# Cross-attention and expert layer on one core: x and the queries prepared in four blocks, with the first block, the mask and the keys of the first batch ahead in the queues

## The chip, the core and the metric

The kernel runs on one core of a Trainium2 chip. The metric is the device time of one execution in microseconds, taken as the median of several runs. The core has four compute engines, which the rows call PE (TensorE, matmul), DVE (VectorE), ACT (ScalarE) and POOL (GpSimd), and SP (SyncE), which here only issues transfers (DMAs). Sixteen DMA engines carry all transfers.

## The reference, cut to what matters

There are 32 batches of 56 query rows of width 256, and each batch attends to 1500 context rows, with 16 query heads over 4 key and value groups.

```
x = x + attention(layernorm(x), ctx, ctx, mask, Wq, Wk, Wv, Wo)
x = x + experts(layernorm(x), gate_w, wg, wu, wd, sg, su, sd)

attention:  Q = q @ Wq / sqrt(16);  K = ctx @ Wk;  V = ctx @ Wv
            scores = Q K^T + slope_h * (k - q);  masked;  softmax;  @ V;  @ Wo
experts:    32 experts, the best 6 by sigmoid score, silu(x wg) * (x wu) @ wd, plus a shared one
```

## The kernel before, in words

The program is written for each engine as a list of instructions in a fixed order; engines and transfers meet at semaphores. There are three stages: a preparation, a loop over the 32 batches, and the output projection with the expert layer. The change lies in the preparation and in the first batches.

**Queries.** All 1792 query rows (`T`) are loaded as 14 tiles of 128 (`x_nat` into `xnat`, which lies in the tile `attn`), normalized on DVE (`layer_norm`: statistics L923 and L926, the square root on ACT, scaling L937), turned by PE in seven pairs (`turn`, L414) and copied back by ACT (L699). PE then makes the queries (L525) in eight pieces of 448 columns (`BLK`): two halves `m` of the heads, four blocks `t` of rows. Each piece is copied twice by ACT (L705, L710) and cut by DVE into three bf16 parts that sum to the f32 value (L947, L949, L951, semaphore `q_cut`). The parts go to DRAM (`q_parts`, L372) and come back as the tile `qst` with heads along the free axis (L377): six bands of 16 partitions hold the parts in the pattern 0, 0, 0, 1, 1, 2, so each half is one write and six reads. Constant rows for the position term and the mask (`c_qrows`, 13 partitions) complete `qst`. For a batch b, POOL's `take_q(b, p)` (L802) multiplies its 56 columns of `qst` by `alive` (whether the batch has an unmasked key) into `qs`.

**Keys and values.** For each batch SP loads the context (`kvin`, 1500 KB). PE projects it in three thirds (`project`, L470), ACT copies the result twice (L689, L690), POOL cuts the keys into three bf16 parts (L824, L827, L830, semaphore `k_cut`), and SP writes the parts to DRAM (`k_parts`, L347) and reads them back as `kst` in bands (three DMAs at L351, and the mask row at L354). PE also turns the values (`turn_v`, L479). Batch b+2's keys are made while batch b is attended to. `kst` has two buffers, one for even and one for odd batches.

**A batch.** The row maximum comes first: 24 units per batch (`unit`, L458 on PE, then a maximum on DVE, L1003), then `turn_max`. Then come the scores again with the maximum folded in (L425), the exponential on ACT (L672) and the values (L439). The table `ORDER` fixes in which order PE, ACT and DVE take these steps: `u.n` is a unit of batch b+1, `st.n` and `pv.n` belong to batch b, `kv.t.h` and `vt.t` are projections and turns of batch b+2. `part(b, ...)` plays the table once, with the kinds left out that its flags leave out. `first_batch` is `part(-2)`, the keys of batch 0; `over_batches` then plays batch -1 (the units of batch 0, the keys of batch 1), batch 0 and so on.

**SP's list.** SP issues all transfers in one queue, in program order, and waits there for semaphores. So a DMA stands behind every wait that is written ahead of it. The mask is prepared on DVE (L911 to L917), its two results go to DRAM at L328 and L329, and SP waits for both at L330 before it goes on to `alive` and to the keys of batch 0.

## Time and profile before

| | us |
|---|---|
| median of three runs | 1344.1 (1342.27 to 1345.73) |
| the profiled execution's own time | 1344.83 |
| its span in the trace | 1343.3 |
| PE busy | 1227.2 (91% of the span) |
| DVE busy | 1006.7 (75%) |
| ACT busy | 639.3 (48%) |
| POOL busy | 614.9 (46%) |

The shares of busy time are means over three unlike stages. What happens in the preparation has to be read from its own stretch of the trace, roughly the first 136 us. The time outside the span is 1.5 us.

### The profile page before, as it was taken

The page shows a single profiled execution, that of the slowest core. Times are in us where ns is not written, and L with a number is a line of the kernel's source. Part 1 is how long each engine was busy: PE and PEld are TensorE (multiplying, and loading weights), DVE is VectorE, ACT ScalarE, POOL GpSimd, SP SyncE. Part 2 cuts the span into 40 slices and gives each one's busy share as a digit, 9 for nine tenths or more (in the row PEclk, how much of TensorE's full clock was granted, in tenths as well). Part 3 has the DMA queues.
Part 4 walks back from the last instruction along what each step waited for, and adds up shares of the span by engine and source line. Part 5 has one row for each costly group of instructions (what it writes and reads, how often), then busy time and mean ns, then how long its engine had stood idle before and what let it go on. Part 6 is the DMA issues. An engine that isn't in the chain of part 4 may idle for free.

```text
span 1343.3 us, 26594 instructions
## 1 busy us (share of the span) xinstructions
PE 1227.2 (91%) x8644; PEld 830.6 (62%) x8644; DVE 1006.7 (75%) x1835; ACT 639.3 (48%) x1084; POOL 614.9 (46%) x557
## 2 busy tenths in 40 slices
PE   3704999999999999999999999787999999999997
PEld 1301555555555555555555555456888888888886
DVE  5304688888888888888888888467777778788776
ACT  1400566666666666666666666434333333333332
POOL 2111345454545454554545453015555555555554
PEclk9755899999999999999999999996999999999999
DMA  7696154545455454545454545800000000000000
GB/s 209 167 143 136 42 162 130 164 126 146 137 138 154 126 161 127 158 129 160 129 163 125 152 131 142 349 16 0 1 0 15 1 1 14 0 0 0 14 0 14
DMA packets 80198, 133.72 MB, mean 100 GB/s; under 512 B 9694, under 2 KB 68862, under 8 KB 79359
## 3 DMA queue, kind: packets, MB, share of 16 engines
q1 hardware_dynamic: 80164, 133.28, 36.2%
q8 instruction: 20, 0.33, 0.1%
q14 instruction: 14, 0.11, 0.0%
HBM read 110.12 MB, written 23.12 MB: 99 GB/s over the span
## 4 chain that ended last, share of the span: by engine, by line
PE 80%; DVE 8%; DMA 6%; issue 2%; SPq 1%; ACT 1%; POOL 1%; DVEq 0%; POOLq 0%; ACTq 0%
PE stp L634 18%; PE sbk L458 14%; PE obk L439 11%; PE stp L425 10%; PE misc L470 10%; PE obk L620 5%; PE misc L620 5%; PE misc L479 3%; DVE maxp L1003 3%; PE stp L540 2%; DMA q_parts<-attn 2%; DMA qst<-q_parts 2%; DMA alive_row<-some 2%; PE sbk L637 2%; PE sbk L488 1%
## 5 line engine op out<-in xcount | busy, mean ns | idle before, releaser
L1003 DVE TENSOR_REDUCE maxp<-sbk 112x1 f32<-112x512 f32 (+1 forms) x768 | 491.3, 672 | 150.1 <-PE sbk L458 147.3
L672 ACT ACTIVATE probs<-stp 128x896 f32<-128x896 f32 (+1 forms) x384 | 337.6, 915 | 73.4 <-PE stp L425 71.1
L458 PE MATMUL sbk<-kst,qs 109*112 109x512 bf16 (+1 forms) x768 | 284.2, 393 | 52.4 <-POOL qs L802 43.9
L824 POOL TENSOR_TENSOR kres<-kvf,kparts 64x512 f32<-64x512 f32 (+1 forms) x96 | 108.8, 1133 | 404.1 <-ACT kvf L690 404.1
L634 PE MATMUL stp<-x2parts,wgup 128*128 (+1 forms) x1248 | 275.1, 369 | 0.7 <-issue 0.7
L634 PEld LDWEIGHTS stp<-x2parts,wgup 128*128 128x128 f32 x1248 | 235.6, 189 | 22.8 <-issue 1.0
L868 POOL TENSOR_TENSOR wgup<-wmoe,wgup 128x512 fp32r<-128x512 f32 x106 | 136.9, 1292 | 195.4 <-ACT wgup L749 195.4
L458 PEld LDWEIGHTS sbk<-kst,qs 109*112 109x112 bf16 x768 | 94.7, 130 | 193.8 <-DVE maxp L1003 117.9
L470 PE MATMUL misc<-kvin,wkv 128*128 128x512 f32 (+1 forms) x384 | 199.6, 604 | 15.6 <-DMA kvin<-ctx_tr 13.2
L425 PE MATMUL stp<-qb,kst 109*128 109x224 bf16 (+1 forms) x1536 | 205.1, 259 | 2.1 <-ACT probs L672 2.1
L425 PEld LDWEIGHTS stp<-qb,kst 109*128 109x128 bf16 (+1 forms) x1536 | 147.2, 100 | 71.7 <-issue 38.3
L439 PE MATMUL obk<-probs,vaug 128*32 128x224 f32 (+1 forms) x3072 | 188.1, 359 | 0.1
L779 ACT ACTIVATE silu<-stp 128x448 f32<-128x448 f32 x104 | 56.7, 545 | 267.8 <-PE sbk L637 267.8
L689 ACT CAST kparts<-misc 64x512 bf16<-64x512 f32 (+1 forms) x96 | 54.6, 569 | 199.9 <-PE misc L470 107.4
L1093 DVE TENSOR_TENSOR gated<-silu,stp 128x448 f32<-128x448 f32 x104 | 64.6, 621 | 81.2 <-ACT silu L779 81.2
L439 PEld LDWEIGHTS obk<-probs,vaug 128*32 128x32 f32 (+1 forms) x3072 | 79.1, 109 | 69.5 <-issue 29.6
L830 POOL TENSOR_TENSOR kparts<-kres,kparts 64x512 bf16<-64x512 f32 (+1 forms) x96 | 108.5, 1130 | 7.5
L1104 DVE TENSOR_TENSOR hidp<-hid,hidp 128x448 fp32r<-128x448 f32 x104 | 107.0, 1029 | 3.6
L827 POOL TENSOR_TENSOR kparts<-kvf,kparts 64x512 bf16<-64x512 f32 (+1 forms) x96 | 108.5, 1130 | 0.0
L620 PE MATMUL obk<-hidp,wdp 128*128 128x448 f32 x312 | 97.4, 420 | 6.4 <-DVE resid L1084 3.6
L873 POOL TENSOR_TENSOR wdp<-wmoe,wdp 128x256 fp32r<-128x256 f32 x104 | 92.4, 888 | 0.0
L470 PEld LDWEIGHTS misc<-kvin,wkv 128*128 128x128 f32 x384 | 71.5, 194 | 30.7 <-issue 17.4
(117 smaller groups left out, 1182.1 us busy)
## 6 DMA issues: line engine op xcount, KB each, us to landing
kvin<-ctx_tr SPq DMA_DIRECT2D x33, 1500.0 KB, 6.3
kst<-k_parts SPq DMA_DIRECT2D x64, 192.0 KB
k_parts<-kparts SPq DMA_DIRECT2D x64, 128.0 KB, 2.5
kst<-k_parts SPq DMA_DIRECT2D x64, 128.0 KB
kst<-k_parts SPq DMA_DIRECT2D x32, 178.5 KB
qst<-q_parts SPq DMA_DIRECT2D x12, 448.0 KB, 14.6
wmoe<-w_moe SPq DMA_DIRECT2D x2, 2688.0 KB, 20.6
wmoe<-w_moe SPq DMA_DIRECT2D x2, 2304.0 KB, 14.1
```

What stands on the lines that cost most here:

```text
L425: mm = pe.matmul(stp[c % 2][0:ks, g // 2, (g % 2) * 224:(g % 2) * 224 + 224], kst[p][:, g, k0:k0 + ks], qb[p][:, g * 224:g * 224 + 224], s ...
L439: mm = pe.matmul(obk[32 * g:32 * g + 32, 0:224], vaug[p][0:ks, c, g, :], probs[c % NPROB][0:ks, g * 224:g * 224 + 224], start=(c == 0), st ...
L458: pe.matmul(sbk[u % 2][0:TQ, 0:ks], qs[n][:, q * TQ:q * TQ + TQ], kst[n][:, q // 2, k0:k0 + ks], start=True, stop=True).then_inc(s_ready, 1)
L470: mm = pe.matmul(misc[:, 0:ks], wkv[:, h, :], kvin[p][:, h, k0:k0 + ks], start=(h == 0), stop=(h == 1))
L620: mm = pe.matmul([obk, misc][h][:, 0:BLK], wdp[k % 2][a][:, h, :], hidp[k % 2][z][:, :], start=(k == 0 and n == 0), stop=(k == NH - 1 and ...
L634: pe.matmul(stp[k % 2][:, o, 0:BLK], wgup[k % 2][a][:, 2 * o + h, :], x2p[z][:, h, bass.ds(t * BLK, BLK)], start=(h == 0 and n == 0), stop ...
L672: nc.scalar.activation(probs[c % NPROB][0:ks, :].rearrange("k (a n) -> k a n", a=2), stp[c % 2][0:ks, :, 0:448], ACT.Exp).then_inc(exp_don ...
L824: nc.gpsimd.tensor_tensor(kres[:, 0:ts], kvf[n][0:64, 0:ts], kparts[n][:, 0, 0:ts], ALU.subtract).then_inc(k_cut, 1)
L827: nc.gpsimd.tensor_tensor(kparts[n][:, 1, 0:ts], kvf[n][0:64, 0:ts], kparts[n][:, 0, 0:ts], ALU.subtract).then_inc(k_cut, 1)
L830: nc.gpsimd.tensor_tensor(kparts[n][:, 2, 0:ts], kres[:, 0:ts], kparts[n][:, 1, 0:ts], ALU.subtract).then_inc(k_cut, 1)
L868: nc.gpsimd.tensor_tensor(wgup[k % 2][1][:, :, :], wmoe[:, k, 0:4, :], wgup[k % 2][0][:, :, :], ALU.subtract).then_inc(gu_cut[1], 1)
L1003: nc.vector.tensor_reduce(maxp[:, q, t:t + 1], sbk[w[1] % 2][0:TQ, 0:THIRD[t][1]], AX_X, ALU.max).then_inc(max_done, 1)
```

## The change

It does six things.

1. x is loaded and normalized in four groups of tiles (`XGROUP`), each with a semaphore of its own, and the queries are made block by block: both halves of the heads of rows 0 to 447 (batches 0 to 7) first. The list of each engine interleaves this with the keys of batch 0 (the new functions `queries`, `keys`, `turns`, `take_kv`, `root_x`, `take_x`, `take_q` on ACT, `norm_x`, `cut_q`).
2. A block of queries goes to DRAM already repeated for the six bands (three writes), and is read back by two DMAs of 96 partitions (`send_q`). SP sends block 0 between the first and the second third of batch 0's keys, and blocks 1, 2 and 3 ahead of batch 1's keys.
3. `c_qrows` is loaded in two pieces, `c_krows` for batch 1 has its own semaphore (`rows1_in`), and `wo`, `gate` and the second context go later in the queue.
4. The mask's two writes are issued by ACT.
5. The units of batch 0 and the keys of batch 1, two plays of `ORDER` before, are one.
6. POOL takes the queries of batches 0 and 1 when block 0 is there, and waits for the other blocks before batch 2.

```diff
 THIRD = [(0, 512), (512, 512), (1024, NK - 1024)]
...
         kres = sb("kres", [64, 512], F32, att)
@@ -141,6 +140,8 @@
...
         qf = [sb(f"qf{p}", [128, BLK], F32, att) for p in range(2)]
...
         small_in = sem("small_in")
@@ -220,7 +219,10 @@
         q_out = sem("q_out")
         q_cut = sem("q_cut")
         qw_done = sem("qw_done")
...
         def over_batches(eng, part):
-            part(-1, -1, 1, kv=True, turn=True)
-            part(-1, -1, 1, nxt=True)
...
+                a, z = XGROUP[g]
+                sync.dma_start(xnat[:, a:z, :], x_nat[a * 128:z * 128].rearrange("(n p) d -> p n d", p=128)) \
+                    .then_inc(x_in[g], 16)
+
+            def load_rows(t0, t1, landed):
+                sync.dma_start(qst[EXTRA:ROWS, :, t0:t1], c_qrows[:, :, t0:t1]).then_inc(landed, 16)
+
             sync.dma_start(maskin, mask).then_inc(mask_in, 16)
-            sync.dma_start(xnat, x_nat.rearrange("(n p) d -> p n d", p=128)).then_inc(x_in, 16)
+            load_x(0)
             sync.dma_start(ident[:, :], c_ident).then_inc(wkv_in, 16)
             sync.dma_start(wkv[:, :, :], w_kv.rearrange("(h p) n -> p h n", p=128)).then_inc(wkv_in, 16)
             load_kvin(0)
             sync.dma_start(wq[:, :, :], w_q.rearrange("(h p) n -> p h n", p=128)).then_inc(wq_in, 16)
+            load_x(1)
             sync.dma_start(kst[0][EXTRA:MASKROW, :, :], c_krows).then_inc(rows_in, 16)
-            load_kvin(1)
-            sync.dma_start(qst[EXTRA:ROWS, :, :], c_qrows).then_inc(rows_in, 16)
-            for dst, src in [(identb[:, :], c_identb), (wo[:, :, :], w_o),
-                             (gate[:, :, :], gate_w.rearrange("(h p) n -> p h n", p=128))]:
-                sync.dma_start(dst, src).then_inc(small_in, 16)
-
-            sync.wait_ge(mask_cut, 3)
-            sync.dma_start(mask_bias, maskb).then_inc(mask_out, 16)
-            sync.dma_start(alive_row, some[:, :]).then_inc(mask_out, 16)
+            load_rows(0, BLK, rows_in)
+            load_x(2)
+            load_x(3)
+            sync.dma_start(identb[:, :], c_identb).then_inc(identb_in, 16)
+
             sync.wait_ge(mask_out, 32)
             sync.wait_ge(ones_set, 2)
             sync.dma_start(alive[0:MASKROW, :], alive_row.rearrange("b o -> o b").to_broadcast([MASKROW, B])) \
                 .then_inc(alive_in, 16)
+
             def part(b, i, p, now=False, nxt=False, turn=False, kv=False, end=False):
                 if now and kv:
                     load_ctx(b + 3, (p + 3) % 2)
                 for t in range(3 if kv else 0):
                     k0, ks = THIRD[t]
                     k = 3 * (b + 2) + t
+                    if isinstance(b, int) and b == -2 and t == 1:
+                        send_q(0)
                     if isinstance(b, int) and b == -2 and t == 2:
-                        load_ctx(2, 0)
+                        load_kvin(1)
                     sync.wait_ge(k_cut, 3 * k + 3)
                     for a, z in [(0, 1), (1, 3)]:
                         if now and a == 1:
@@ -364,18 +373,29 @@
                 src = ctx_tr[bass.ds(r, 1)].rearrange("o (h p) k -> p (o h) k", p=128)
                 sync.dma_start(kvin[n][:, :, :], src).then_inc(kvin_in[n], 16)
 
+            def send_q(t):
+
+                sync.wait_ge(q_cut, 6 * (t + 1))
+                for n in range(3):
+                    b0, nb = QBANDS.index(n), QBANDS.count(n)
+                    q = qparts[t % 2][:, n:n + 1].rearrange("r n m t -> r n (m t)")
+                    sync.dma_start(q_parts[t, b0:b0 + nb].rearrange("b r m t -> r b (m t)"),
+                                   q.to_broadcast([128, nb, 2 * BLK])).then_inc(qw_done, 16)
+                sync.wait_ge(qw_done, 48 * (t + 1))
+                for m in range(2):
+                    sync.dma_start(qst[0:BANDS, m * 8:m * 8 + 8, t * BLK:t * BLK + BLK],
+                                   q_parts[t, :, :, m].rearrange("b (d h) t -> (b d) h t", h=8)).then_inc(qst_in[t], 16)
+
             first_batch(part)
 
-
-            for m in range(2):
-                sync.wait_ge(q_cut, 3 * NBLK * (m + 1))
-                sync.dma_start(q_parts[m], qparts[m]).then_inc(qw_done, 16)
-                sync.wait_ge(qw_done, 16 * (m + 1))
-                if m == 1:
-                    sync.dma_start(kst[1][EXTRA:MASKROW, :, :], c_krows).then_inc(rows_in, 16)
-                for band, n in enumerate(QBANDS):
-                    sync.dma_start(qst[band * DH:band * DH + DH, m * 8:m * 8 + 8, :],
-                                   q_parts[m, :, n].rearrange("(d h) t -> d h t", h=8)).then_inc(qst_in, 16)
+            sync.dma_start(kst[1][EXTRA:MASKROW, :, :], c_krows).then_inc(rows1_in, 16)
+            load_ctx(2, 0)
+            send_q(1)
+            load_rows(BLK, T, rows2_in)
+            for dst, src in [(wo[:, :, :], w_o), (gate[:, :, :], gate_w.rearrange("(h p) n -> p h n", p=128))]:
+                sync.dma_start(dst, src).then_inc(small_in, 16)
+            for t in range(2, NBLK):
+                send_q(t)
 
             over_batches(sync, part)
...
+                if u == 0 and isinstance(b, int) and b == 1:
+                    pe.wait_ge(rows1_in, 16)
...
+            def queries(t):
+                pe.wait_ge(xt_done, XGROUP[t][1] // 2)
+                for m in range(2):
+                    k = 2 * t + m
+                    if k >= 4:
+                        pe.wait_ge(q_out, 2 * (k - 3))
                     for h in range(2):
-                        mm = pe.matmul(qbank[t][:, 0:BLK], wq[:, h, m * 128:m * 128 + 128],
+                        mm = pe.matmul(qbank[k % 4][:, 0:BLK], wq[:, h, m * 128:m * 128 + 128],
                                        xnT[:, h, bass.ds(t * BLK, BLK)], start=(h == 0), stop=(h == 1))
                     mm.then_inc(q_ready, 1)
...
+            keys(0)
+            turns(0)
+            pe.wait_ge(wq_in, 16)
+            queries(0)
+            turn_v(0, 0, 0)
+            keys(1)
+            turns(1)
+            turn_v(0, 0, 1)
+            keys(2)
+            queries(1)
+            turns(2)
+            queries(2)
+            turns(3)
+            queries(3)
+
             pe.wait_ge(q_out, 4 * NBLK)
-            pe.wait_ge(small_in, 48)
+            pe.wait_ge(identb_in, 16)
             over_batches(pe, part)
...
+            act.wait_ge(mask_cut, 3)
+            act.dma_start(mask_bias, maskb).then_inc(mask_out, 16)
+            act.dma_start(alive_row, some[:, :]).then_inc(mask_out, 16)
...
+            def root_x(g):
+                a, z = XGROUP[g]
+                act.wait_ge(var_done, g + 1)
+                nc.scalar.activation(std[:, a:z], var[:, a:z], ACT.Sqrt).then_inc(std_done, 1)
...
+            def take_q(t):
+                for m in range(2):
+                    k = 2 * t + m
+                    act.wait_ge(q_ready, k + 1)
+                    if t >= 2 and m == 0:
+                        act.wait_ge(qw_done, 48 * (t - 1))
+                    nc.scalar.mul(qparts[t % 2][:, 0, m, :], qbank[k % 4][:, 0:BLK], DH ** -0.5).then_inc(q_out, 1)
+                    if k >= 2:
+
+                        act.wait_ge(q_cut, 3 * (k - 1))
+                    nc.scalar.mul(qf[k % 2][:, :], qbank[k % 4][:, 0:BLK], DH ** -0.5).then_inc(q_out, 1)
+
...
+            root_x(0)
+            take_kv(0, 0, 0)
+            take_x(0)
+            root_x(1)
+            take_q(0)
+            take_v(0, 0, 0)
+            take_kv(0, 0, 1)
+            take_x(1)
+            take_v(0, 0, 1)
+            take_kv(0, 0, 2)
+            root_x(2)
+            take_q(1)
+            take_x(2)
+            root_x(3)
+            take_q(2)
+            take_x(3)
+            take_q(3)
...
-                    if turn and not now and t == 2:
-
-                        pool.wait_ge(ones_set, 4)
-                        pool.wait_ge(rows_in, 48)
-                        pool.wait_ge(alive_in, 16)
-                        pool.wait_ge(qst_in, 16 * 2 * NBAND)
-                        take_q(0, 0)
-                        take_q(1, 1)
-
...
+                        if isinstance(b, int) and b == 0:
+                            pool.wait_ge(rows2_in, 16)
+                            for n in range(1, NBLK):
+                                pool.wait_ge(qst_in[n], 32)
...
             first_batch(part)
+
+            pool.wait_ge(ones_set, 4)
+            pool.wait_ge(rows_in, 32)
+            pool.wait_ge(alive_in, 16)
+            pool.wait_ge(qst_in[0], 32)
+            take_q(0, 0)
+            take_q(1, 1)
             over_batches(pool, part)
...
+            def norm_x(g):
+                dve.wait_ge(x_in[g], 16)
+                layer_norm(xnat, 128, range(*XGROUP[g]), g + 1, xn_done)
+
+            def cut_q(t):
+                for m in range(2):
+                    k = 2 * t + m
+                    q = qparts[t % 2][:, :, m]
+                    dve.wait_ge(q_out, 2 * (k + 1))
+                    nc.vector.tensor_tensor(qres[:, :], qf[k % 2][:, :], q[:, 0], ALU.subtract).then_inc(q_cut, 1)
+                    dve.wait_ge(q_cut, 3 * k + 1)
+                    nc.vector.tensor_copy(q[:, 1], qres[:, :]).then_inc(q_cut, 1)
+                    dve.wait_ge(q_cut, 3 * k + 2)
+                    nc.vector.tensor_tensor(q[:, 2], qres[:, :], q[:, 1], ALU.subtract).then_inc(q_cut, 1)
+                    dve.wait_ge(q_cut, 3 * k + 3)
+
+            norm_x(0)
+            norm_x(1)
+            cut_q(0)
+            norm_x(2)
+            cut_q(1)
+            norm_x(3)
+            cut_q(2)
+            cut_q(3)
```

Two places in the lists show what the prediction speaks of. The first is SP's list from the last keys of batch 0 to the first keys of batch 1. Before, it stands so:

```order
34 L354 DMA kst<-mask_bias 1x4x476
35 L372 DMA q_parts<-qparts 128x5376
36 L377 DMA qst<-q_parts 16x8x1792 x6
37 L372 DMA q_parts<-attn 128x5376
38 L375 DMA kst<-c_krows 12x6000
39 L377 DMA qst<-q_parts 16x8x1792 x6
40 L347 DMA k_parts<-kparts 64x512
41 L347 DMA k_parts<-kparts 64x2x512
```

In the change the same stretch of SP's list, from blocks 1 and 2 on (block 0 has been sent earlier), is this:

```order
38 L374 DMA kvin<-ctx_tr 128x2x1500
39 L382 DMA q_parts<-qparts 128x3x896
40 L382 DMA q_parts<-qparts 128x2x896
41 L382 DMA q_parts<-qparts 128x896
42 L386 DMA qst<-q_parts 96x8x448 x2
43 L321 DMA qst<-c_qrows 13x16x1344
44 L396 DMA wo<-w_o 128x1024
45 L396 DMA gate<-gate_w 128x2x32
46 L382 DMA q_parts<-qparts 128x3x896
47 L382 DMA q_parts<-qparts 128x2x896
48 L382 DMA q_parts<-qparts 128x896
49 L386 DMA qst<-q_parts 96x8x448 x2
```

Blocks 1, 2 and 3 now stand where the two halves stood, still ahead of the first `k_parts` of batch 1; what is read back has 96 partitions at once instead of 16, and what is written is twice as much.

The second place is PE's list where batch 0's units begin. Before, the keys of batch 1 (L470, L479) come first as a whole and the units (L458) follow:

```order
10 L470 MATMUL misc<-kvin,wkv 128x512 x2
11 L479 MATMUL misc<-ident,kvf 128x128 x4
12 L470 MATMUL misc<-kvin,wkv 128x512 x2
13 L479 MATMUL misc<-ident,kvf 128x128 x4
14 L470 MATMUL misc<-kvin,wkv 128x476 x2
15 L458 MATMUL sbk<-kst,qs 112x512 x16
16 L458 MATMUL sbk<-kst,qs 112x476 x8
17 L488 MATMUL sbk<-identb,nparts 3x112 x8
```

In the change L480 is the unit, L492 the projection and L501 the turn of the values:

```order
14 L480 MATMUL sbk<-kst,qs 112x512
15 L501 MATMUL misc<-ident,kvf 128x128 x3
16 L501 MATMUL misc<-ident,kvf 92x128
17 L480 MATMUL sbk<-kst,qs 112x512 x2
18 L492 MATMUL misc<-kvin,wkv 128x512
19 L480 MATMUL sbk<-kst,qs 112x512 x4
20 L492 MATMUL misc<-kvin,wkv 128x512
21 L480 MATMUL sbk<-kst,qs 112x512 x5
22 L501 MATMUL misc<-ident,kvf 128x128 x4
```

The units of batch 0 no longer wait behind the whole of batch 1's projections, but they are spread between them.

## Rows read from the trace of the kernel before

**Rows 1.** Busy time by stretch (start:end, length, then PE, PEld, DVE, ACT, POOL; clock; DMA).

```profile
72.00:113.00 41.00, 0.00 (x0) 0.00 (x0) 0.00 (x0) 0.00 (x0) 0.00 (x0) 0.52 0.97 139
113.00:136.00 23.00, 15.86 (x32) 4.59 (x32) 17.01 (x31) 1.00 (x2) 6.48 (x5) 0.50 0.48 134
136.00:866.00 730.00, 716.79 (x6324) 419.75 (x6324) 600.05 (x1154) 454.46 (x687) 351.25 (x300) 1.00 0.51 149
```

**Rows 2.** Who waited for whom, 0 to 140 us (total, times, longest).

```profile
PE sbk L458 <- POOL qs L802: 43.9, 1, 43.9
POOL qs L802 <- DMA qst<-q_parts: 41.6, 1, 41.6
```

**Rows 3.** The chain that ended last, 0 to 140 us (start, duration, what).

```profile
9.91 21.30 DMA alive_row<-some
...
42.94 3.37 PE stp L525 x4
46.33 0.55 ACT qparts L705
...
47.34 0.64 DVE qres L947
...
49.08 0.64 DVE qres L947
...
54.31 4.64 DMA q_parts<-qparts
...
63.65 23.27 DMA q_parts<-attn
...
90.47 22.81 DMA qst<-q_parts
...
115.26 0.66 PE sbk L458
...
133.47 0.20 DVE sbk L960
...
136.38 0.64 PE sbk L458
```

**Rows 4.** Timeline of SP's issues, 27 to 135 us (start, issue time, what).

```profile
31.57 1.20 SPq L347 DMA_DIRECT2D k_parts<-kparts  x2
35.76 1.91 SPq L351 DMA_DIRECT2D kst<-k_parts  x3
37.71 0.71 SPq L354 DMA_DIRECT2D kst<-mask_bias  x1
...
44.12 0.44 SPq L365 DMA_DIRECT2D kvin<-ctx_tr  x1
...
51.13 1.88 SPq L351 DMA_DIRECT2D kst<-k_parts  x3
...
113.64 1.87 SPq L351 DMA_DIRECT2D kst<-k_parts  x3
```

**Rows 5.** Timeline of PE and POOL, first third of batch 0's keys.

```profile
13.22 3.75 PE L470 MATMUL misc<-kvin,wkv 128*128 128x512 f32 x4 [13.22 <-DMA kvin<-ctx_tr]
...
18.18 1.12 PE L479 MATMUL misc<-ident,kvf 128*128 128x128 f32 x4 [1.21 <-ACT kvf L690]
...
20.70 1.15 POOL L830 TENSOR_TENSOR kparts<-kres,kparts 64x512 bf16<-64x512 f32 x1
```

**Rows 6.** Transfers, 4 to 16 us: the loads of x and the first context.

```profile
DMA packets 2505, 4.07 MB, mean 339 GB/s; under 512 B 92, under 2 KB 2158, under 8 KB 2493
```

**Rows 7.** Transfers, 66 to 81 us: only L377's reads of qst are under way.

```profile
DMA packets 584, 1.87 MB, mean 125 GB/s; under 512 B 65, under 2 KB 65, under 8 KB 582
```

**Rows 8.** Transfers, 55 to 58.5 us: the write of one half at L372.

```profile
DMA packets 136, 1.38 MB, mean 393 GB/s; under 512 B 8, under 2 KB 8, under 8 KB 8
```

**Rows 9.** Transfers, 112 to 126 us, slices of 0.35 us; one issue (KB, us to landing).

```profile
GB/s 161 143 94 0 0 0 0 0 67 152 293 281 152 167 44 97 94 120 193 62 0 0 0 0 29 132 307 281 181 164 41 98 76 120 196 33 0 0 0 0
...
k_parts<-kparts SPq DMA_DIRECT2D x1, 64.0 KB, 2.0
```

More of the change, by code:

```diff
@@ L222, in build @@
         qw_done = sem("qw_done")
-        qst_in = sem("qst_in")
+        qst_in = [sem(f"qst_in{t}") for t in range(NBLK)]
+        rows1_in = sem("rows1_in")
+        rows2_in = sem("rows2_in")
+        identb_in = sem("identb_in")
         kvin_in = [sem("kvin_in0"), sem("kvin_in1")]
@@ new lines, in take_x @@
+            def take_x(g):
+                a, z = XGROUP[g]
+                for n in range(a // 2, z // 2):
+                    act.wait_ge(xt_ready, n + 1)
+                    nc.scalar.copy(xnT[:, :, n * 256:n * 256 + 256],
+                                   sbk[n % 2][:, :].rearrange("p (h t) -> p h t", h=2)).then_inc(xt_done, 1)
+            def take_q(t):
[8 more added lines that the diff above has]
+                    nc.scalar.mul(qf[k % 2][:, :], qbank[k % 4][:, 0:BLK], DH ** -0.5).then_inc(q_out, 1)
```

86 lines of the change are left out of this document (29 added, 57 removed).

## The prediction

> **What bounds the kernel now.** I read the busy time by stretch first. From 136 to 866 us, the 32 batches, PE is busy 716.8 of 730 us at the full clock [rows 1]: PE bounds the loop, and the change leaves the loop as it is. So only the time up to the first full batch can move. In that stretch no engine does anything from 72 to 113 us while the DMA engines are 97% busy, and from 113 to 136 us PE runs at half clock on the units of batch 0 alone [rows 1]. The list of waits says what it is: PE waited 43.9 us for POOL's `qs`, and POOL 41.6 us for `qst` from DRAM [rows 2]. The chain gives the pieces [rows 3]: 21.3 us until the mask's second write landed (issued at 9.91), queries from 42.94, then 4.64 us for writing half 0, 23.27 us for half 1's write (behind half 0's six reads), 22.81 us for half 1's reads, units of batch 0 from 115.26, their end at 133.47, and at 136.38 the first instruction of the loop's first batch. That last mark, 136.4, is what I follow: after it the same list of work runs.
>
> **The change part by part.**
>
> *Lead of the queue and the mask.* The keys of batch 0 start when `kvin` lands, at 13.22, and x stands ahead of it in the queue [rows 5]. With ten of x's 14 tiles (1.31 MB) moved behind it, at 339 GB/s [rows 6], that is 3.9 us earlier, about 9.4. POOL's third cut ended at 20.70 + 1.15 = 21.85, 8.6 us after the projection began [rows 5]; so now near 18. SP could take it only at 31.57 [rows 4], because it sat waiting for the mask. With the mask issued by ACT that wait is out of SP's list; I expect SP at the cut when it is ready, 13 us earlier than before. ACT pays two issues before its first square root. That is 2 us at most by the issue times in rows 4, hidden by the wait for `kvin`.
>
> *Block 0's queries.* They need the projection of the first third (3.75 us), the turning of four x tiles (twice 1.12 us, from the four transposes at L479 [rows 5]), ACT's copies (about 1.1 us after that), two query pieces (3.37 us each at the half clock, 1.7 if it has risen [rows 3]), ACT's two copies (46.33 to 47.34, 1.0 us) and DVE's cut (1.74 us per piece, 47.34 to 49.08 [rows 3]). From 9.4: 13.2, 15.5, 16.6, then the second piece at 21.7 to 23.4, then its copies and its cut: 24.4 to 26.1. I take 25. Normalizing the first four tiles lies beside the wait for `kvin`.
>
> *A block's write and read.* A block holds 6 x 128 x 896 x 2 bytes = 1.376 MB both ways: twice the bytes written before, as many read. For the write, 393 GB/s (3.5 us) was reached with long rows [rows 8], and 281 GB/s (4.9 us) in a full slice of the key transfers [rows 9], whose pieces are about as short. I take 300 GB/s, 4.6 us. For the read the ends are far apart: 339 GB/s (4.1 us), the loads of x and context [rows 6], and 125 GB/s (11.0 us), the old reads of 16 partitions each [rows 7]. The nearest in shape are the reads of `kst` (48, 32 and 16 partitions in short pieces), which touch 281 to 293 GB/s in a full slice [rows 9]. A little under that I take 230 GB/s, 6.0 us. Issue and landing cost 1.8 us per hand-over: 64 KB took 2.0 us to land, 0.2 of it data [rows 9].
>
> The old reads kept the engines busy at 125 GB/s, though the loads of x reach 339 through the same engines [rows 6, 7], so the number of engines is not what held them. The Trainium skill, SBUF — State Buffer, Door 1: The DMA port swizzle, says that a transfer's rate depends on how many of 16 ports its partitions reach; 16 neighbouring ones reach four, by its figures some 109 GB/s, and 96 reach all. The trace agrees roughly, with 125. [...]
>
> *The sum on SP's queue*, whose transfers go in order, so that each of the four blocks' writes and reads delays the keys of batch 1 behind them:
> - 25.0: block 0 cut. Write 1.8 + 4.6: 31.4.
> - Read 6.0, the key parts of the second third behind it 0.6, hand-over 1.8: 39.8.
> - Four issues for `kst` take 2.6 us (35.76 to 38.42 [rows 4]): 42.4. Context 1 and the third third's parts: 7.0, as from 44.12 to 51.13 [rows 4]: 49.4.
> - Issues 2.6 and 0.4, context 2 (1.54 MB at 339 GB/s, 4.5), write of block 1 4.6, hand-over 1.8: 63.3.
> - Read of block 1 6.0, the rest of `c_qrows` (0.56 MB on 13 partitions, 125 GB/s: 4.5), `wo` and `gate` 1.6, write of block 2 4.6, 1.8: 81.8.
> - Read of block 2 6.0, write of block 3 4.6, 1.8: 94.2.
> - Read of block 3 6.0, the first key parts of batch 1 0.6, 1.8: 102.6.
> - `kst` of batch 1: its fourth issue begins 2.0 us on and lands 2.0 later: 106.6.
>
> At about 107 the loop's first batch can begin, where it began at 136.4. Gain: 136.4 - 107 = 29.4 us.
>
> *What batch 0's units do meanwhile.* DVE's last cut waits for block 1's write to land, since block 3 reuses block 1's tile: 63.3, ACT's copies of two pieces 2.0, the cut of the last 1.7, about 67. The 24 units take 18.2 us (115.26 to 133.47), the end of a play 2.9 (133.47 to 136.38 [rows 3]). If nothing of batch 1's projections lies beside the units, they add 3 x 6 us (3.75, 1.0, 1.1 and a copy [rows 3, 5]). So this ends between 88 and 106: under the 107, just. It costs nothing unless the queue is faster than I think, and then it is the floor.
>
> *What is late next.* The second and third thirds of batch 1's keys follow the first by 5.6 us each: four issues 2.6, two issues of the parts 1.2 [rows 4], landing 1.8. A play of the table takes 22.8 us (730 us for 32 [rows 1]), so units 8 and 16, which want them, come about 7.6 and 15 us in: they fit, with 2 to 4 us to spare. POOL's wait for all four blocks is met before batch 1's first keys are, since they stand behind the blocks in the queue. The semaphores and the new tiles cost nothing, nor do the later `wo` and `gate`: PE wants them only after the loop.
>
> The profiled execution took 1344.8, 0.7 above the median 1344.1. 1344.8 - 29.4 = 1315.4; against the median 1314.7. I say **1315**.
>
> **The rivals.**
> - *The reads stay slow.* 96 partitions gain nothing: four reads at 11.0 us, 4 x 5.0 = 20 us later: 1335. For it: the same sixteen engines. Against it: the bursts of the `kst` reads [rows 9].
> - *Short pieces make it slower than before.* A read is now in pieces of 448 values, a quarter of the old. If a piece costs what an old piece costs (15 us x 16 engines / 584 packets = 0.41 us [rows 7]), 96 pieces per engine take 39 us, 33 more in each of four reads: 1447. It decides from a read of 13.4 us on, where the 29.4 us are used up. Against it: 2158 packets under 2 KB went among 2505 in 12 us [rows 6], 0.077 us per packet and engine.
> - *The queue is fast and the units are the floor.* At 4.1 and 3.5 us the queue is 12 us earlier, at 95; the units end near 97, the middle of their bounds: about 1305. For it: the loads of x.
> - *The wait only moves*: batch 0's units could begin near 45 us by block 0 alone, 70 earlier, yet most of that is given back, since blocks 1 to 3 stand ahead of batch 1's keys. This is in my sum; without it I would have said 1280 or less.
>
> **How the numbers follow.** My sum 0.76, fast queue 0.11, slow reads 0.09, slower than before 0.04. About 0.3% (4 us) is what this kernel's runs can tell from no change. The first two cases are faster, and nearly all of the third (1335 is 0.7% below): faster 0.93, same 0.03, slower 0.04. The sum's own bounds are 1305 (both ends fast) to about 1336 (reads at the slow end, 4.9 for the write). I leave the slow end's last part out: **1304 to 1332**.
>
> **What would show it.** Right: the mask's writes land before 18 us; SP issues the first `k_parts` near 18; block 0 is written at 25; each read of a block takes 5 to 7 us; the first `k_parts` of batch 1 are issued near 95 to 100, and PE's last long wait before the loop ends near 107, on `kst`. Wrong: reads of 11 us, writes in short pieces far above 5 us, a wait of PE on `qs` again, or units of batch 0 that end after the keys of batch 1 are there. A loop that starts as early and yet runs slower would show as PE idle after 136 us, which nothing in the change's lists suggests.

## The result, and the profile after

The changed kernel takes 1320.7 us (median of four runs, 1318.1 to 1322.6), the kernel before 1343.8 beside it (1342.3 to 1345.7). The ratio is 0.983, with a 95% interval from 0.981 to 0.985: 23 us faster. The forecast was 1315, with a range from 1304 to 1332: right in sign and mechanism, too hopeful by 5.7 us.

The profiled execution of the changed kernel took 1322.6 us (span 1320.8), that of before 1344.8 (1343.3), so the trace has 22.5 us to explain. I read the same views as before. First the busy time by stretch (columns as in [rows 1]); the stretches are cut at the new marks.

```profile
42.00:69.00 27.00, 9.85 (x19) 4.25 (x18) 8.74 (x14) 4.19 (x9) 3.36 (x2) 0.63 0.69 216
69.00:92.00 23.00, 18.93 (x46) 7.84 (x45) 17.77 (x32) 3.29 (x8) 6.81 (x6) 0.67 0.91 195
92.00:112.40 20.40, 0.56 (x8) 0.38 (x8) 0.98 (x4) 1.00 (x2) 3.19 (x3) 0.56 0.75 192
136.00:866.00 730.00, 716.99 (x6232) 417.95 (x6225) 593.11 (x1153) 442.79 (x672) 342.48 (x293) 1.00 0.51 149
```

The loop is as it was: 717.0 us of PE in 730, against 716.8 [rows 1]. The stretch without any work, 41 us long before [rows 1], is gone, and in its place PE does the units of batch 0 from 69 to 92 us. But PE stands still before them, from 54 to 68 us, and again behind them, from 92 to 112 us. The list of waits of the changed kernel (0 to 135 us) says for what:

```profile
PE sbk L480 <- ACT qf L763: 14.5, 1, 14.5
PE sbk L480 <- DMA kst<-mask_bias: 19.4, 1, 19.4
ACT qparts L759 <- DMA q_parts<-qparts: 18.9, 1, 18.9
```

The wait of 43.9 us for `qs` [rows 2] has become one of 19.4 us for `kst`, the keys of batch 1, and one of 14.5 us ahead of the units. The shorter wait comes from PE's list, which takes up the units only when ACT has copied the queries of all four blocks; the last row is ACT, which may not overwrite block 1's parts before they are written. What SP did meanwhile is the timeline of its issues (start, issue time, what), and what bound the end of it is the chain:

```profile
22.11 1.22 SPq L356 DMA_DIRECT2D k_parts<-kparts  x2
...
27.84 2.44 SPq L382 DMA_DIRECT2D q_parts<-qparts  x3
33.62 1.28 SPq L386 DMA_DIRECT2D qst<-q_parts  x2
...
42.69 1.86 SPq L360 DMA_DIRECT2D kst<-k_parts  x3
...
52.28 1.89 SPq L360 DMA_DIRECT2D kst<-k_parts  x3
...
66.14 1.27 SPq L386 DMA_DIRECT2D qst<-q_parts  x2
...
86.23 1.26 SPq L386 DMA_DIRECT2D qst<-q_parts  x2
...
99.13 1.24 SPq L386 DMA_DIRECT2D qst<-q_parts  x2
100.41 1.37 SPq L356 DMA_DIRECT2D k_parts<-kparts  x2
107.97 1.87 SPq L360 DMA_DIRECT2D kst<-k_parts  x3
```

```profile
2.69 10.84 DMA kvin<-ctx_tr
13.67 3.75 PE misc L492 x4
...
109.88 2.55 DMA kst<-mask_bias
112.47 0.67 PE sbk L480
```

Each issue at L386 stands behind the wait for its block's writes, so its start is the moment at which that block was in DRAM: 33.6, 66.1, 86.2 and 99.1. Each issue at L360 stands behind the landing of its `k_parts`, and behind every transfer ahead of those in the queue. PE's first unit of batch 1 begins at 112.47, where [rows 3] has 136.38: 23.9 us earlier. The span is 22.5 shorter. Of the 1.4 us between the two, about 0.6 are given back within the loop (its last copy `qb<-sbk` is at 825.8 instead of 849.1) and 0.8 behind it; the four runs of the changed kernel have spans from 1316.3 to 1320.8, so I don't explain them.

### The profile page after: what moved, and what is told of

Its sections match the earlier page's. It is cut to its first block, busy times and chain, and to the rows that moved or that the text cites. A ratio compares the mean times of both kernels' runs of the same rounds, so it can differ in the third digit from the quotient of the medians.

```text
span 1320.8 us, 26632 instructions
## 1 busy us (share of the span) xinstructions
PE 1225.6 (93%) x8644; PEld 831.8 (63%) x8644; DVE 1014.7 (77%) x1853; ACT 639.0 (48%) x1087; POOL 615.3 (47%) x557
## 4 chain that ended last, share of the span: by engine, by line
PE 82%; DVE 7%; DMA 5%; issue 2%; SPq 1%; ACT 1%; POOL 1%; DVEq 0%; POOLq 0%; ACTq 0%
PE stp L677 19%; PE sbk L480 13%; PE obk L459 11%; PE misc L492 10%; PE stp L445 10%; PE obk L663 5%; PE misc L663 5%; PE misc L501 3%; DMA q_parts<-qparts 3%; DVE maxp L1088 2%; PE stp L582 2%; PE sbk L680 2%; DMA k_parts<-kparts 2%; PE sbk L510 1%; DMA kvin<-ctx_tr 1%
## 5 line engine op out<-in xcount | busy, mean ns | idle before, releaser
L480 PE MATMUL sbk<-kst,qs 109*112 109x512 bf16 (+1 forms) x768 | 281.3, 390 | 42.1 <-DMA kst<-mask_bias 19.4
L492 PE MATMUL misc<-kvin,wkv 128*128 128x512 f32 (+1 forms) x384 | 199.4, 602 | 15.1 <-DMA kvin<-ctx_tr 13.7
L480 PEld LDWEIGHTS sbk<-kst,qs 109*112 109x112 bf16 x768 | 94.7, 130 | 182.8 <-DVE maxp L1088 116.1
L492 PEld LDWEIGHTS misc<-kvin,wkv 128*128 128x128 f32 x384 | 71.7, 194 | 27.8 <-issue 15.6
```

Of the source, the lines that this page charges most:

```text
L480: pe.matmul(sbk[u % 2][0:TQ, 0:ks], qs[n][:, q * TQ:q * TQ + TQ], kst[n][:, q // 2, k0:k0 + ks], start=True, stop=True).then_inc(s_ready, 1)
L492: mm = pe.matmul(misc[:, 0:ks], wkv[:, h, :], kvin[p][:, h, k0:k0 + ks], start=(h == 0), stop=(h == 1))
```

## The experiments

Eleven kernels ran. One mark serves to compare their traces: the end of the loop's first full batch, DVE's copy `qb<-sbk` behind its last unit. It lies at 161.2 us in the kernel before and at 137.4 in the changed one.

### Does the number of partitions of a read matter?

The prediction held that reads of 96 partitions are fast, and had as a rival that they gain nothing, since the same sixteen engines carry them. This is the changed kernel with each block read by 12 DMAs of 16 partitions; the pieces keep their 896 bytes.

```diff
                 for m in range(2):
-                    sync.dma_start(qst[0:BANDS, m * 8:m * 8 + 8, t * BLK:t * BLK + BLK],
-                                   q_parts[t, :, :, m].rearrange("b (d h) t -> (b d) h t", h=8)).then_inc(qst_in[t], 16)
+                    for b in range(NBAND):
+                        sync.dma_start(qst[b * DH:b * DH + DH, m * 8:m * 8 + 8, t * BLK:t * BLK + BLK],
+                                       q_parts[t, b, :, m].rearrange("(d h) t -> d h t", h=8)).then_inc(qst_in[t], 16)
```

> The change with each block read back by twelve DMAs of 16 partitions, pieces of 448 values as in the change. Theory (partitions reached set the rate): each block's read takes 11 to 12 us of data instead of 6.9, four of them ahead of batch 1's keys: 17 to 20 us slower than the change, about 1339. Rival (short pieces are what costs, not the partitions): no change, 1321. Rival (issue time counts: ten more issues per block): 6 us per block, 24 us slower.

Measured: 1335.1 us, ratio to the kernel before 0.993 (0.990 to 0.996), 14.4 us slower than the changed kernel, less than the 17 to 20 expected. In the traces the four steps of SP's list that hold a read grew by 5.0, 4.1, 3.9 and 4.0 us, 17.0 together; this run's profile was 1.2 us ahead where the first read was issued. The transfers in the middle of a block's read, first of the changed kernel (36 to 41 us), then of this one (36 to 44 us):

```profile
DMA packets 1348, 1.19 MB, mean 239 GB/s; under 512 B 17, under 2 KB 1348, under 8 KB 1348
```

```profile
DMA packets 1193, 0.95 MB, mean 119 GB/s; under 512 B 129, under 2 KB 1193, under 8 KB 1193
```

With the same pieces, 16 partitions at a time give half the rate, and nearly the rate of the old reads [rows 7]. The pieces are not what sets it. Nor is the size of a transfer: the old reads had 448 KB each and these have 112. Nor is the time to issue them, the last rival above:

```profile
32.39 7.64 SPq L387 DMA_DIRECT2D qst<-q_parts  x12
```

Twelve issues take 7.6 us for 1.376 MB, which would allow 180 GB/s. What is left, by elimination, is the reach of the partitions.

1335 us is also what the prediction's rival of slow reads would have come to. That is partly chance. Its read of 11.0 us is borne out (10.4 to 11.7 here, reckoned as in the table further down), but it adds 20 us to a forecast that was 5.7 too low, where 14.4 us were measured.

By the Trainium skill, SBUF — State Buffer, Door 1: The DMA port swizzle, the rate goes with the ports that are reached; at 1 MiB it has 104 GB/s for 16 partitions and 328 for all 128. The trace agrees roughly for the 16 (119); 96 partitions, which that table does not have, stayed at 239. The Trainium skill, DMA: Bandwidth & Descriptors, Rules for kernel authors, advises against two transfers to disjoint halves of the partitions, because both halves share the same sixteen engines, and for one transfer of 128. No run here tried halves.

### The reads and writes alone, in the kernel before

The kernel before, with its two halves written in six bands and read by one DMA of 96 partitions each; nothing else of the change.

```diff
-                sync.dma_start(q_parts[m], qparts[m]).then_inc(qw_done, 16)
+                for n in range(3):
+                    b0, nb = QBANDS.index(n), QBANDS.count(n)
+                    sync.dma_start(q_parts[m, b0:b0 + nb].rearrange("b r t -> r b t"),
+                                   qparts[m][:, n:n + 1].to_broadcast([128, nb, T])).then_inc(qw_done, 16)
...
-                for band, n in enumerate(QBANDS):
-                    sync.dma_start(qst[band * DH:band * DH + DH, m * 8:m * 8 + 8, :],
-                                   q_parts[m, :, n].rearrange("(d h) t -> d h t", h=8)).then_inc(qst_in, 16)
+                sync.dma_start(qst[0:BANDS, m * 8:m * 8 + 8, :],
+                               q_parts[m].rearrange("b (d h) t -> (b d) h t", h=8)).then_inc(qst_in, 16)
```

> The kernel before with one part of the change: each half of the queries goes to DRAM repeated for six bands (three writes) and is read back by one DMA of 96 partitions; no blocks, mask as before. Theory (the gain is the shorter reads of qst in SP's queue): per half 2.75 MB written at about 300 GB/s and read at about 200 GB/s (the change's reads took 6.9 us for 1.376 MB); half 1's write no longer lands 23 us after its issue, and the units of batch 0 begin near 100 instead of 115; 12 to 18 us faster than before, about 1329. Rival (16 or 96 partitions are the same sixteen engines, and the writes are doubled): reads stay at 125 GB/s, 8 us slower, about 1352. Second rival (the order by blocks brings the gain): no change, 1344.

Measured: 1333.2 us, ratio 0.990 (0.987 to 0.994), 9.9 us faster; its mark is at 149.8, 11.4 earlier. A good part of the gain needs no blocks, but less of it than the 12 to 18 us expected. The reads are not the reason, they ran at the 200 GB/s expected. The doubled write of half 0 kept SP for 10.2 us (54.7 to 64.9), where the single one took 4.6 [rows 3], and half 1's write still landed 19.8 us after its issue, behind half 0's read. The units of batch 0 began at 103.9, not near 100. The read of a half (68 to 78 us):

```profile
DMA packets 75, 2.07 MB, mean 207 GB/s; under 512 B 1, under 2 KB 1, under 8 KB 3
```

Here the pieces are long (27.6 KB, 2.07 MB in 75 packets), and the rate is no better than with 896 bytes.

### The mask's writes alone, and with the long rows

The kernel before, with the mask's two writes moved from SP to ACT:

```diff
-            sync.wait_ge(mask_cut, 3)
-            sync.dma_start(mask_bias, maskb).then_inc(mask_out, 16)
-            sync.dma_start(alive_row, some[:, :]).then_inc(mask_out, 16)
...
+            act.wait_ge(mask_cut, 3)
+            act.dma_start(mask_bias, maskb).then_inc(mask_out, 16)
+            act.dma_start(alive_row, some[:, :]).then_inc(mask_out, 16)
```

> The kernel before with one part of the change: the mask's two writes are issued by ACT. Theory: SP reaches the first k_parts when the cut is ready, at 21.9 instead of 31.6, and everything behind it (x's turning, the queries, their transfers) moves with it: 9 to 10 us faster, about 1334. Rival (queues interleave on the same engines, so only the issue time is saved): the mask lands as late as before, behind the long rows of c_qrows, and the time falls by at most 2 us.

Measured: 1340.3 us (ten runs), ratio 0.998 (0.996 to 1.000), only 2.8 us faster. That is near the rival's number, but not by the rival's reason: the mask was in DRAM at 14.0 instead of 31.2 [rows 3]. SP's issues show where the gain stopped:

```profile
24.24 1.21 SPq L344 DMA_DIRECT2D k_parts<-kparts  x2
33.29 1.91 SPq L348 DMA_DIRECT2D kst<-k_parts  x3
```

SP came to the first `k_parts` 7.3 us earlier than in [rows 4], and not the 9.7 expected, because the context landed 2.5 us later here (15.7 instead of 13.2 [rows 5]). Then they took 9.05 us until SP could go on, instead of 4.2. Ahead of them in the queue stood `c_qrows`, 13 rows of 57 KB. So the next kernel leaves three quarters of these rows for later, besides:

```diff
-            sync.dma_start(qst[EXTRA:ROWS, :, :], c_qrows).then_inc(rows_in, 16)
+            sync.dma_start(qst[EXTRA:ROWS, :, 0:BLK], c_qrows[:, :, 0:BLK]).then_inc(rows_in, 16)
...
+            sync.dma_start(qst[EXTRA:ROWS, :, BLK:T], c_qrows[:, :, BLK:T]).then_inc(rows2_in, 16)
```

> The kernel before with the mask's writes on ACT and, besides, the constant rows of the queries (13 rows of 57 KB) in two pieces, of which the second (three quarters) is issued behind the reads of half 1. With the mask alone the gain was 2.8 us: SP came to the first key parts 7.3 us earlier, but these took 8.5 us to land behind the long rows. Theory: the long rows held 13 of the 16 engines; without three quarters of them the first key parts land in 2 to 4 us, batch 0's keys and the queries' first write come 7 to 9 us earlier than in the kernel before, and the time is about 1335. Rival: the projection and DVE's cuts of the queries are what is late then (half 0 was cut at 51 in the kernel before, whatever the keys did), and the gain stays at 3: 1340.

Measured: 1337.3 us, ratio 0.994 (0.992 to 0.996), 6.4 us faster; the mark is at 153.4, 7.8 earlier. Its same two issues:

```profile
24.03 1.21 SPq L345 DMA_DIRECT2D k_parts<-kparts  x2
27.60 1.89 SPq L349 DMA_DIRECT2D kst<-k_parts  x3
```

3.6 us instead of 9.05: the long rows were what held the first keys. The time came 2 us above the expectation, nearer to it than to the rival.

### All three together: what is left for the blocks

> The kernel before with three edits together, each tried on it already: the writes repeated for the bands and the reads of 96 partitions (alone 1333.2, in the profile -11.6), the mask's writes on ACT, and the long constant rows in two pieces (these two 1337.3, in the profile -7.6). No blocks: halves of the heads, all rows at once. Theory: these act on stretches of the same chain that follow each other, so they add: -17 to -19 us, 1325 to 1327, and the blocks and the order of x are worth only the 4 to 6 us that are left to 1320.7. Rival: with the head of the list shorter the queries' cut becomes what is waited for (half 0 cut at 45 to 51 whatever the keys do), so that some of it overlaps and the sum is smaller: 1330, and the blocks are worth 9 us.

Measured: 1326.9 us, ratio 0.987 (0.984 to 0.989), 16.7 us faster. The two parts alone gave 9.9 and 6.4, together 16.3: they add. By the mark they gave 11.4 and 7.8, and together 20.2 (141.0). So about 17 of the 23 us come from three edits that need no blocks. The blocks, the groups of x and the joined plays are worth the 6 us from 1326.9 to 1320.7, or 3.5 by the mark; the intervals of the two ratios overlap by a little, so that rest is not measured well. Why it is so little is seen in this version's issues and waits:

```profile
99.02 1.87 SPq L349 DMA_DIRECT2D kst<-k_parts  x3
```

```profile
PE sbk L459 <- POOL qs L806: 33.1, 1, 33.1
```

SP issues batch 1's first `kst` at 99.0, 9 us earlier than in the changed kernel (107.97), but the units of batch 0 begin only at 95 us and end at 115, and they are now what the loop waits for. In the changed kernel the units lie beside the transfers, and the queue is 9 us longer.

### Is it the early first block?

The changed kernel with block 0 sent behind all three thirds of batch 0's keys:

```diff
-                    if isinstance(b, int) and b == -2 and t == 1:
-                        send_q(0)
...
             first_batch(part)
 
+            send_q(0)
```

> Block 0 is sent behind the keys of batch 0 instead of between their first and second third; all else as in the changed kernel. Theory: what bounds the start of the loop's first batch is the queue's total ahead of batch 1's keys, not block 0 by itself; the same transfers in another order end at nearly the same time, so batch 1's first keys are there within 2 us of 112.5. Block 0 is then read back near 56 to 60 instead of 42.3, the units of batch 0 end some 8 to 15 us later, near 100 to 107, still ahead of the keys: 1320 to 1324. Rival: it is the early first block that brings the gain, and a block that comes 15 us later costs 15 us: 1335.

Measured: 1319.6 us (1317.3 to 1320.7), ratio 0.981 (0.979 to 0.984): no change. Block 0 was in DRAM at 49.1 instead of 33.6, and the batch-1 keys came at nearly the same time (113.1 instead of 112.5). From its waits (60 to 145 us):

```profile
PE sbk L479 <- DMA kst<-mask_bias: 19.4, 1, 19.4
PE sbk L479 <- ACT qf L762: 11.4, 1, 11.4
```

The wait for the keys has the same 19.4 us. That the first block comes first buys nothing in this program, and the second row says why: PE waits for the copies of all four blocks anyway, so its units began at 68.9 here and at 68.1 in the changed kernel, and ended only 0.7 us later instead of the 8 to 15 expected. The start of the loop fits what stands in SP's queue ahead of batch 1's keys. One reserve: in this profile the first context landed at 11.2, 2.3 us earlier than in the changed kernel, so the other order may have cost about as much.

### Do the joined plays matter?

The changed kernel with the units of batch 0 and the keys of batch 1 as two plays again:

```diff
-            part(-1, -1, 1, nxt=True, kv=True, turn=True)
+            part(-1, -1, 1, kv=True, turn=True)
+            part(-1, -1, 1, nxt=True)
```

> The changed kernel with the units of batch 0 and the keys of batch 1 as two plays of the table again, the keys first. Theory: in the changed kernel the units ended at 91.4 and PE then waited 19.4 us for batch 1's keys, so the order of these plays costs nothing as long as both end before 112: 1320.7, the units' end between 92 and 101, the first batch still at 112 to 113. Rival: joining the plays is a part of the gain by itself (the batch-1 keys are cut later without it, or the units end after 112): 1323 to 1330.

Measured: 1317.7 us (1316.2 to 1319.6), ratio 0.980 (0.978 to 0.982). PE's wait for the keys, from the same view:

```profile
PE sbk L481 <- DMA kst<-mask_bias: 10.2, 1, 10.2
```

The units end 8 us later and PE waits 9 us less, for the same keys (there at 111.1 instead of 112.5; in the other versions with the same transfers they came between 111.0 and 113.1). The intervals of this version and of the changed kernel overlap, so its 3 us are not shown to be a gain. A loss they are not.

### Where the mask's writes stand in the changed kernel

In the changed kernel the first context landed at 13.5, where the prediction had 9.4. First the mask's writes wait for that context; then, in a second version, SP issues them again, behind the loads.

```diff
             act.wait_ge(mask_cut, 3)
+            act.wait_ge(kvin_in[0], 16)
             act.dma_start(mask_bias, maskb).then_inc(mask_out, 16)
```

> ACT issues the mask's two writes only when the context of batch 0 has landed. In the changed kernel the context's last packet ended at 11.28 but its landing was seen at 13.53, two tenths before the mask's second write, which was issued at 5.87 and seen at 13.71. Theory: the landing of the context is held back by the mask's scattered small writes, which share its engines; then it lands near 11.5 here, the first third is cut about 2 us earlier (20 instead of 22.1), provided that the mask, now issued near 11.5, is in DRAM by then, and the kernel is some 2 us faster: 1318 to 1319. Rival: the landing is late by itself (the last packets' own completion); then it stays at 13.5, the mask lands near 20 or later, and the time is 1321, or up to 3 us more if the mask's landing comes after the first third's cut.

```diff
-            act.wait_ge(mask_cut, 3)
-            act.dma_start(mask_bias, maskb).then_inc(mask_out, 16)
-            act.dma_start(alive_row, some[:, :]).then_inc(mask_out, 16)
...
+            sync.wait_ge(mask_cut, 3)
+            sync.dma_start(mask_bias, maskb).then_inc(mask_out, 16)
+            sync.dma_start(alive_row, some[:, :]).then_inc(mask_out, 16)
             sync.wait_ge(mask_out, 32)
```

> The changed kernel with the mask's two writes issued by SP again, behind the loads and ahead of its wait for them. Theory: with the long rows behind the first keys the place of the mask's writes is worth little: issued near 9 to 11 they land near 20 (9.8 us after their issue, as in the version that held them back until the context had landed), by which time the first third is not yet cut (22.1), so SP loses nothing and the context lands a little earlier, as there: 1319 to 1321. Rival: the mask's place on ACT is what lets SP reach the first third at 22, and on SP the landing comes after the cut, as in the kernel before (31.6): 1325 to 1330.

Measured: 1320.0 us (ratio 0.982, 0.980 to 0.984) and 1319.5 (0.981, 0.979 to 0.984). Neither differs from the changed kernel. The chain of the first version begins:

```profile
2.69 7.67 DMA kvin<-ctx_tr
10.87 9.84 DMA alive_row<-some
21.69 2.98 DMA k_parts<-kparts
```

The context landed at 10.4, 3.2 us earlier than in the changed kernel, and its projection began at 10.5; in the second version it began at 11.2. In six versions with the mask's writes beside the load the landing lay between 11.2 and 13.7. The versions of the kernel before show the same: with the writes on SP, behind the load, the context landed at 13.2 (before) and 13.4 (wide reads alone), and in the three with the writes on ACT at 15.6 to 16.6. So these writes hold it, by up to 3 us. But the mask itself now landed at 20.7, SP waited for it, and `k_parts` went out at 21.1 instead of 22.1: one wait took the other's place. In the second version the mask landed at 21.0 and `k_parts` went out at 21.4. This also says what the mask's move to ACT is worth in the changed kernel: nothing that these runs can tell. On ACT the context comes late, on SP the mask does, and SP gets to the first third at nearly the same time.

### Fewer transfers ahead of the keys

If the queue ahead of batch 1's keys is the bound, what is moved behind them should pay. In this version of the changed kernel SP sends blocks 2 and 3 among the keys of batches 2 and 3, and POOL waits for them in the loop:

```diff
+                    if isinstance(b, int) and b in (0, 1) and t == 1:
+                        write_q(b + 2)
+                    if isinstance(b, int) and b in (0, 1) and t == 2:
+                        read_q(b + 2)
...
-            for t in range(2, NBLK):
-                send_q(t)
```

> The change with blocks 2 and 3 written and read behind the first two batches' key transfers instead of ahead of batch 1's keys (POOL waits for blocks 1 to 3 in the loop). Theory (what stands in SP's queue ahead of batch 1's keys sets the start of the first batch): the first batch starts when the units of batch 0 end, near 94.5 instead of 112.5: 15 to 18 us faster than the change, about 1304. Rival (the units or the clock set it, or the loop's first batches pay it back because their keys come late behind the blocks): 1315 to 1321.

Measured: 1316.3 us, ratio 0.978 (0.975 to 0.982), 4.4 us faster than the changed kernel, and that gain is not clear of the runs' spread. It is the rival's time (1315 to 1321), not the theory's (1304). In the second version SP writes all four blocks early, and ACT issues the reads of blocks 1 to 3 during batches 0 and 1, in its own queue; `wo` and `gate` come behind the loop.

```diff
+READS = {(0, ("st", 3)): 1, (1, ("st", 3)): 2, (1, ("st", 11)): 3}
...
+        def read_q(eng, t):
+            eng.wait_ge(qw_done[t], 48)
...
+                    if now and isinstance(b, int) and (b, w) in READS:
+                        read_q(act, READS[b, w])
```

> The four writes stay on SP ahead of batch 1's keys, but the reads of blocks 1 to 3 are issued by ACT, in the loop's first two batches, and POOL waits for them before batch 2 of each buffer. wo and gate are loaded behind the loop. Three reads of 6.9 us and as many hand-overs are out of SP's list, so that batch 1's first keys are there near 86 to 90 and the units of batch 0, which end near 92, are the floor: the loop's first batch starts near 95 instead of 112.5. Theory: what cost the version with blocks 2 and 3 behind the keys its gain was the order of SP's list (keys of batches 2 and 3 stood behind the blocks' transfers); with the reads in a queue of their own the loop's batches keep their 23 us and the time is 1303 to 1306. Rival: the transfers share the sixteen engines whatever the queue, the keys of batches 2 and 3 come late all the same, and some 10 us are given back: 1313 or more.

Measured: 1310.3 us (1308.9 to 1312.6), ratio 0.975 (0.972 to 0.977): 10 us faster than the changed kernel, the best version here. Between theory (1303 to 1306) and rival (1313 or more). The ends of the batches tell why, DVE's copies `qb<-sbk` in the changed kernel, with blocks 2 and 3 later, and with the reads on ACT:

```profile
137.43 0.63 DVE L1061 COPY qb<-sbk 3x896 bf16<-3x896 bf16 x1 [0.65 <-PE sbk L510]
...
160.40 0.63 DVE L1061 COPY qb<-sbk 3x896 bf16<-3x896 bf16 x1 [0.65 <-PE sbk L510]
...
183.29 0.63 DVE L1061 COPY qb<-sbk 3x896 bf16<-3x896 bf16 x1 [0.65 <-PE sbk L510]
```

```profile
116.24 0.63 DVE L1068 COPY qb<-sbk 3x896 bf16<-3x896 bf16 x1 [0.65 <-PE sbk L517]
...
145.62 0.63 DVE L1068 COPY qb<-sbk 3x896 bf16<-3x896 bf16 x1 [0.65 <-PE sbk L517]
...
177.55 0.63 DVE L1068 COPY qb<-sbk 3x896 bf16<-3x896 bf16 x1 [0.65 <-PE sbk L517]
```

```profile
116.76 0.63 DVE L1066 COPY qb<-sbk 3x896 bf16<-3x896 bf16 x1 [0.65 <-PE sbk L513]
...
146.04 0.63 DVE L1066 COPY qb<-sbk 3x896 bf16<-3x896 bf16 x1 [0.65 <-PE sbk L513]
...
170.06 0.63 DVE L1066 COPY qb<-sbk 3x896 bf16<-3x896 bf16 x1 [0.65 <-PE sbk L513]
```

Both begin the loop 21 us earlier than the changed kernel, and both give part of it back: a batch takes 23 us there, but 29.4 and 31.9 with the blocks in SP's list, 29.3 and 24.0 with the reads on ACT. After three marks 5.7 us of the 21 are left in the one and 13.2 in the other. A queue of its own keeps a read out of SP's order of waits, but the sixteen engines stay shared. While ACT's first read ran (98 to 114 us), the next context took 12.0 us to land; the median of the changed kernel is 6.4. It was still in time for its projection. What the chain goes through are the key parts, which took 7.1 and 7.6 us to land beside ACT's reads (median of the largest in the changed kernel: 2.8):

```profile
kvin<-ctx_tr SPq DMA_DIRECT2D x1, 1500.0 KB, 12.0
qst<-q_parts ACTq DMA_DIRECT2D x2, 672.0 KB, 10.1
```

```profile
106.32 7.13 DMA k_parts<-kparts
...
123.83 7.55 DMA k_parts<-kparts
```

## Why the prediction was right, and which terms missed

**The mechanism.** The sum on SP's queue is what the changed kernel does. The units of batch 0 ended near 92 us, within the bounds given (88 to 106) and under the queue's end, and PE's last long wait is for `kst`. The wait moved, as the fourth of the rivals had it. Narrowing the reads (14.4 us slower) and sending blocks later (the loop begins 21 us earlier, though the time does not follow) show it most directly; parting the plays and holding block 0 back (no loss in either) fit it. That the early block 0 could not help, since PE waits for all four blocks, is in the prediction's own bounds: it has the units wait for block 1's write, so the 45 us of its last rival was never open to this program.

**The terms.** Between the marks of the sum, with the time that SP's timeline and the chain show:

| mark | predicted | measured | this step's miss |
|---|---|---|---|
| block 0 cut, its write issued | 25.0 | 27.8 | +2.8 |
| block 0 written | 31.4 | 33.6 | -0.6 |
| its read and the second third's parts landed | 39.8 | 42.7 | +0.7 |
| the third third's parts landed | 49.4 | 52.3 | 0.0 |
| block 1 written | 63.3 | 66.1 | 0.0 |
| block 2 written | 81.8 | 86.2 | +1.6 |
| block 3 written | 94.2 | 99.1 | +0.5 |
| first parts of batch 1 landed | 102.6 | 108.0 | +0.4 |
| `kst` of batch 1 there | 106.6 | 112.5 | +0.5 |

5.9 us in all. Half of it is one step, the lead of the queue: the context was to land at 9.4 and landed at 13.5, and SP issued the first `k_parts` at 22.1, not near 18. I had priced only the bytes that no longer stand ahead of it, and not the mask's writes, which now run beside it. That is 4.1 us, of which the way to block 0's cut hid a part: from the landing it took 14.0 us (to 27.5) instead of the 15.6 of the sum, because the two pieces of queries ran in 3.3 us together (granted clock 0.90 from 13 to 42 us), where I had 5.1 to 6.8. With the mask's writes held back the context landed at 10.4. Holding them back gains nothing, since SP then waits for the mask.

The read of a block was given 6.0 us and took 6.4 to 6.7 (9.1 and 8.8 us less the 0.6 and 1.8 of the sum); its write was given 4.6 and took 4.0. So the choice of 230 GB/s, by the bursts of the `kst` reads (which touch 307 in [rows 9], and not only 293), was near: 239 GB/s in the middle of a read, less at its ends. The write's 300 GB/s was a little low: from 29.5 to 33 us, the end of block 0's write included, it ran at 323. Between block 1 and block 2, with read and write at these values, the rows `c_qrows` and `wo` and `gate` took 7.7 us together instead of 6.1.

**A part with a wrong reason.** The move of the mask was to bring SP to the cut 13 us earlier. By itself it brought 2.8 us in all, because the first keys still stood behind the long rows in SP's queue and the context landed later. With the rows shortened too it was 6.4, and in the changed kernel the mask could as well have stayed on SP.

**The rivals.** Short pieces that make a read slower than before: no, they ran at 239 GB/s. The fast queue: no. Slow reads: not in the changed kernel, but the narrow reads brought that case about, with reads of about its 11.0 us; that both come to 1335 is partly chance, as said above.

## What to carry to other kernels

Where one queue issues everything, the time at which the last needed transfer lands is the sum of all that stands ahead of it; here taking transfers out or making them wide paid, and changing the order ahead of that point did not. Read a wait's end twice: what it waits for, and what is queued behind it and next to it, since a wait that goes can leave the same queue just as full. Transfers that are moved into a loop that looks half idle on the DMA engines (share 0.51 [rows 1]) are paid for there if each of its steps waits on a round trip through DRAM: of 21 us, 15.5 were given back in one version and 7.5 in the other.

## What the runs showed of the hardware

- Reads of 96 partitions in 896-byte pieces ran at 239 GB/s, those in 27.6 KB pieces at 207: longer pieces were not faster here. Reads of 16 partitions ran at 119 and 125 [rows 7].
- A block of 1.376 MB in 1792-byte pieces went out in about 4.0 us (an estimate: 5.8 from issue to the next one, less 1.8 for the hand-over), 344 GB/s; the long rows had 393 [rows 8].
- 13 rows of 57 KB in the queue kept the small transfer behind them from landing for some 9 us; with a quarter of their bytes there it took 3.6.
- A load of 1500 KB landed up to 3 us later when two small writes of another queue ran beside it (11.2 to 13.7 against 10.4 and 11.2 without them, and 15.6 to 16.6 against 13.2 and 13.4). The Trainium skill, DMA: Bandwidth & Descriptors, Queues, rings and completion order, says that a completion is counted only after every earlier write of the same engine, across its queues. That would do this; no run here shows the mechanism, only the landing.
